# One repeating program per engine in place of a loop with barriers, and two GpSimd subtractions and masks in pieces

**Trace summary.** One profiled execution on the slowest core, in us unless ns is written; L12 is line 12 of the kernel. 1 busy time (PEld: TensorE's weight loads), 2 busy tenths in 40 slices (PEclk: granted clock), 3 DMA queues, 4 the chain that ended last, 5 costly groups with the idle time before them and its releaser, 6 DMA issues. The chain is left out here.

```text
span 3087.4 us, 84336 instructions
## 1 busy us (share of the span) xinstructions
PE 2619.3 (85%) x34975; PEld 1639.9 (53%) x34975; DVE 1971.6 (64%) x4304; ACT 1793.6 (58%) x2803; POOL 1396.2 (45%) x1952
## 2 busy tenths in 40 slices
PE   2769799897989979798897979979797997979877
PEld 0336547364564736556473655737455473645626
DVE  6267584756848476684757658575675847568463
ACT  1246557474665747566474656647465574756645
POOL 2025437262552636346172543717264372625526
PEclk9779899898999989899898989989898998989979
DMA  1000000000000000000000000000000000000000
GB/s 38 1 4 2 9 2 6 5 5 6 2 9 1 6 5 2 9 2 9 2 6 5 2 9 2 6 5 6 5 2 9 2 6 5 2 9 2 9 1 5
DMA packets 21119, 17.14 MB, mean 6 GB/s; under 512 B 1872, under 2 KB 20464, under 8 KB 20592
## 3 DMA queue, kind: packets, MB, share of 16 engines
q1 hardware_dynamic: 20720, 11.28, 1.2%
HBM read 7.08 MB, written 4.19 MB: 4 GB/s over the span
## 5 line engine op out<-in xcount | busy, mean ns | idle before, releaser
L869 POOL TENSOR_TENSOR pl<-scratch,ph 128x256 f16<-128x256 f32 x1280 | 816.2, 670 | 241.4 <-ACT ph L509 240.0
L830 POOL TENSOR_TENSOR km<-front_space,head_rows 96x512 f16<-96x512 f16 x268 | 270.4, 1036 | 1083.9 <-PE scores_a L947 839.6
L860 POOL TENSOR_TENSOR kql<-scratch,kqh 128x512 f16<-128x512 f32 x256 | 289.7, 1157 | 336.7 <-ACT kqh L509 336.7
L1374 ACT ACTIVATE scratch<-scores_b 128x1024 f32<-128x1024 f32 x320 | 327.5, 1024 | 157.0 <-PE scores_b L1156 133.5
L1585 DVE TENSOR_REDUCE tops<-peaks_b 128x2 f32<-128x1024 f32 (+2 forms) x384 | 321.3, 865 | 118.7 <-PE peaks_b L1116 118.5
L1439 DVE TENSOR_REDUCE amin<-peaks_a 128x2 f32<-128x512 f32 (+1 forms) x448 | 307.4, 686 | 115.9 <-PE peaks_a L913 112.3
L1299 ACT ACTIVATE front_space<-scores_a 128x512 f32<-128x512 f32 x448 | 265.8, 593 | 187.5 <-PE scores_a L947 186.6
L909 PE MATMUL peaks_a<-mask_a,identb 128*128 128x512 bf16 x448 | 192.9, 431 | 188.5 <-issue 124.3
L509 ACT ACTIVATE ph<-scratch 128x1024 f16<-128x1024 f32 x320 | 337.9, 1056 | 5.4
L1178 PE MATMUL out_b<-vbh,ph 128*128 128x65 f16 x2560 | 284.8, 194 | 0.0
L1180 PE MATMUL out_b<-vbh,pl 128*128 128x65 f16 x2560 | 284.2, 193 | 0.0
(11 more groups left out here) (319 smaller groups left out, 6930.6 us busy)
## 6 DMA issues: line engine op xcount, KB each, us to landing
x_in<-in_L_attn_a_x SPq DMA_DIRECT2D x17, 256.0 KB, 2.7
out<-x_b SPq DMA_DIRECT2D x16, 256.0 KB, 2.3
kqh<-in_L_attn_b_Wkv SPq DMA_DIRECT2D x1, 1024.0 KB, 5.0
scratch<-in_L_attn_b_Wq SPq DMA_DIRECT2D x1, 512.0 KB
wout<-in_L_attn_b_Wout SPq DMA_DIRECT2D x1, 512.0 KB
scratch<-in_L_attn_a_Wqkv SPq DMA_DIRECT2D x1, 192.0 KB
nv_sb<-in_L_attn_b_null_kv SPq DMA_DIRECT2D x12, 4.0 KB
wproj<-in_L_attn_a_Wproj SPq DMA_DIRECT2D x1, 64.0 KB
```

Of the source, the lines that this page charges most:

```text
L830: nc.gpsimd.tensor_tensor(km[0:ROWS, kt % 3, g * GR:(g + 1) * GR, :], ka4[0:ROWS, g, kt * P:(kt + 1) * P].unsqueeze(1).broadcast_to([ROWS, ...
L860: nc.gpsimd.tensor_tensor(kql[:, a % 8 // 4, pair_of(a), :], raw[:, a % 8, :], kqh[:, a % 8 // 4, pair_of(a), :], ALU.subtract).then_inc(b ...
L869: ins = nc.gpsimd.tensor_tensor(pl[:, f % RING, s], pf[:, f % 3, s], ph[:, f % RING, s], ALU.subtract)
L1374: act.activation(pf[:, f % 3, :], Z1[:], ACT.Exp).then_inc(b_exp, 1)
```

**Starting point.**

- time, median of 3: 3087.91 us
- the profiled execution: its time, its span: 3089.29 us, 3087.4 us
- TensorE (PE) busy: 2619.3 us, 85%
- VectorE (DVE) busy: 1971.6 us, 64%
- ScalarE (ACT) busy: 1793.6 us, 58%
- GpSimd (POOL) busy: 1396.2 us, 45%
- instructions: 84336
- mean granted TensorE clock: 0.922

**Computes.**

```python
x = L0_attn_a_x                                   # (16, 512, 128) f32
x = x + attn_a(layernorm(x), Wqkv, Wproj)         # 16 heads of 8, window 128 + every 64th key, causal
x = x + ffn(layernorm(x), W_r, W_k, W_v, mu_r, mu_k)
x = x + attn_b(layernorm(x), norm_g, norm_b, Wq, Wkv, q_scale, k_scale, null_kv, Wout)
x = x + ffn(layernorm(x), W_r, W_k, W_v, mu_r, mu_k)

# attn_b: q = l2norm(ln(x) @ Wq) * q_scale; k = l2norm([null_k, x @ Wk]) * k_scale   (16 heads of 64)
#         out = softmax(8 q k^T + alibi, causal) @ [null_v, x @ Wv];  return out @ Wout
# ffn:    r = sigmoid(mix(mu_r) @ W_r.T); k = relu(mix(mu_k) @ W_k.T) ** 2;  return r * (k @ W_v.T)
#         mix(mu) = mu * x + (1 - mu) * x shifted by one token
```

**Patch.** The loop and the four programs become one stretch of straight code per engine. Semaphores are no longer cleared: every wait is for a count that includes all sequences before. `woven` repeats the table and starts each stream with a negative count (`LAG`), so that steps of sequences below 0 or above 15 are left out. The tables themselves are new in detail, with the same number of steps of each stream per repetition. Waits that the barrier had made needless (`a_keys`, `va_ready`, `vg_ready`, `x_copied`, `x_stored`, `BK.f_done`) are added. The copy of `x_next` to `x_f` moves from the projection steps of the front to the start of P. `km` and `kql` are made in two instructions of half the width, with one signal after the second.

```diff
+        def woven(engine):
+            count = {c: -LAG[engine][c] for c in STEPS}
+            order = []
+            for c in WEAVE[engine] * (NS + 4):
+                seq, n = divmod(count[c], STEPS[c])
+                count[c] += 1
+                if 0 <= seq < NS:
+                    order.append((c, seq, n))
+            return order
...
+        def at(s, count):
+            return now[0] * each[s.num] + count
...
-                        nc.gpsimd.tensor_tensor(km[0:ROWS, kt % 3, g * GR:(g + 1) * GR, :],
-                                                ka4[0:ROWS, g, kt * P:(kt + 1) * P].unsqueeze(1).broadcast_to([ROWS, GR, P]),
-                                                head_rows[0:ROWS, :].unsqueeze(2).broadcast_to([ROWS, GR, P]),
-                                                ALU.mult).then_inc(a_masked if kt == 3 else a_keys, 1)
+                        for j in range(0, GR, 2):
+                            ins = nc.gpsimd.tensor_tensor(km[0:ROWS, kt % 3, g * GR + j:g * GR + j + 2, :],
+                                                          ka4[0:ROWS, g, kt * P:(kt + 1) * P].unsqueeze(1).broadcast_to([ROWS, 2, P]),
+                                                          head_rows[0:ROWS, j:j + 2].unsqueeze(2).broadcast_to([ROWS, 2, P]),
+                                                          ALU.mult)
+                        ins.then_inc(a_masked if kt == 3 else a_keys, 1)
...
-                            pool.wait_ge(b_nhi, a + 1)
-                            nc.gpsimd.tensor_tensor(kql[:, a % 8 // 4, pair_of(a), :], raw[:, a % 8, :],
-                                                    kqh[:, a % 8 // 4, pair_of(a), :], ALU.subtract).then_inc(b_nlo, 1)
+                            pool.wait_ge(b_nhi, at(b_nhi, a + 1))
+                            for j in range(2):
+                                s = slice(256 * j, 256 * j + 256)
+                                ins = nc.gpsimd.tensor_tensor(kql[:, a % 8 // 4, pair_of(a), s], raw[:, a % 8, s],
+                                                              kqh[:, a % 8 // 4, pair_of(a), s], ALU.subtract)
+                            ins.then_inc(b_nlo, 1)
...
+                        if u == 0:
+                            pe.wait_ge(va_ready, at(va_ready, 1))
+                        if i < 3:
+                            pe.wait_ge(a_keys, at(a_keys, 3 * ((h0 + nh - 1) // GR + 1)))
+                        else:
+                            pe.wait_ge(a_masked, at(a_masked, h0 // GR + 1))
...
-        streams(PROJECT_ONLY, None)
-        streams(FRONT_ONLY, None, load=x[1])
-        with nc.Fori(0, NS - 1) as seq:
-
-            streams(BOTH, seq, load=x[(seq + 2) % NS])
-        streams(BACK_ONLY, NS - 1)
+        streams()
```

**Outcome.** Run time went down by 4.9%.

The changed kernel takes 2936.25 us (median of 4 runs, 2933.70 to 2937.96) beside 3087.41 us for the kernel before (median of 4): ratio 0.9511, 95% interval 0.9494 to 0.9527. 151 us are gained, where 212 us were predicted; the time lies 1.25 us above the upper end of the range.

A forecast was written before the change was run, and what follows sets the result against it. TensorE was taken to bound most of a pass, except at the turn of the loop. Saving 12.5 us at each of 17 turns, 212 us, with GpSimd's extra time at nearly nothing, gave 3088 - 212 = 2876 us, between 2815 and 2935 us.

The forecast's parts named there:

- The stop goes entirely: At the barrier between passes: the stop, 134.9 us in the rows, lies on every engine's path and goes entirely.
- the overlap behind the stop: At the turn, VectorE's layer-norm chain runs while TensorE finishes the pass before: 8.9 us in place of 20, 11 saved.
- The clock: TensorE behind the stop: 6.93 us of work at half clock would take about 3.5 us, up to 3.5 us more saved.
- Nearly nothing reaches the end: GpSimd's masks and low halves in pieces: 47 us more, as much at most for masks; of this nearly nothing reaches the end.
- The rival: New orders give TensorE waits as long as the barrier's, some 95 us of GpSimd on the path: near 3150 us; slower 0.03.

The follow-up runs named there:

- the first cut in the back stream: The changed kernel without three of four tiles of the back stream's second normalisation (statistics and scaling), from the second sequence on: 2916.90 us, ratio 0.9440.

**Why the prediction was right in its direction and wrong in its size.**

**The main cause of the gain is the end of the stop between two passes.** With the loop and the barriers gone, but the old tables and whole GpSimd operations, the kernel took 2966.51 us beside 3087.9 us: 121 of the 151 us. The stop had two parts. With the loop written out as straight code and every barrier kept the kernel took 3031.40 us, so the return of the loop cost 55 us (the stop fell from 8.9 to 5.0 us). The other 66 us are those of the barriers, at which all engines drain, the output store is awaited and the semaphores are cleared; smaller parts of the change are in this figure (waits added, the copy to `x_f` moved, the projections of a 17th input left out) and were not priced.

**"The stop goes entirely" was right of the stop and not of its time.** The prediction took 134.9 us of stops, which 16 of the 17 turns show. Their rows are gone, but with only the loop and the barriers taken away TensorE's idle time fell by 95 us (468.1 to 373.2 us). Some 40 us came back as other waits, 23.6 us of them where TensorE waits for VectorE's reductions of the first attention's peaks (35.4 to 59.0 us).

**The step that failed is the overlap behind the stop.** The prediction took 12.5 us per turn, 212 us in all, of which only 134.9 us were stops. The other 77 us were to come because the layer-norm chain on VectorE could run while TensorE still finished the pass before, with TensorE then 94% busy and in part at a higher clock. Loop and barriers gave 121 us, 7.1 us per turn: 5.4 us per turn or 91 us less than forecast, and less than the stops alone. From the last add to the first copy TensorE was busy for 66% of the time (18.91 of 28.70 us, and 57% before), not for 94%. The chain did not run earlier, because it belongs to the back stream itself (the second attention with its feed-forward): `x_f`, the input of that stream, may be overwritten only when the last add of the sequence before has read it, and the kernel starts the next normalisation only when the second feed-forward is done, as that still uses the back stream's banks and buffers. So add, feed-forward, two normalisations and transposes stand in series between two sequences, barrier or not. In the trace the way from the add to the first copy of a projection shrank from 36.7 to 28.7 us, 6.5 us of it the gap itself (6.94 to 0.47 us). That this stretch of work holds the turn is shown by a pair of cuts: with 3.65 us per pass of normalising left out of the chain the kernel took 2882.07 us, 54 us less, and with 3.56 us per pass left out of the front stream's normalisations, which stand ahead of the turn, 2932.70 us, 3.6 us less. So neither VectorE's load in the whole pass nor TensorE's sum of work holds it. Still open is how much VectorE's other work within the turn adds to the chain: it is busy for 9.01 of 10 us there.

**The clock was counted as a gain of its own and gave little.** Up to 3.5 us per turn were added because TensorE worked at 0.50 behind the barrier. The mean granted clock rose from 0.922 to 0.945, and TensorE's busy time fell by 33.9 us. Some 13 us of that are the projections of the 17th input; the other 21 us, 1.2 us per turn, are an estimate of what the clock gave. At the turn itself TensorE still works at 0.66 and 0.50 in 1400 to 1410 us, where it is short of work as before. By the Trainium skill, "TensorE: Matmul & The Clock Gate", part 1 (the HAM clock gate), the clock follows how busy the array has been; the trace agrees, since it falls to 0.50 at 1385 us too, where no stop is but TensorE had been busy for 2.51 of 5 us.

**GpSimd's pieces were judged rightly as a cost and missed as a gain.** "Nearly nothing reaches the end" was said of their extra time, forecast at up to 95 us; GpSimd's busy time did rise, by 66.7 us, and the pieces made the kernel faster all the same. With both undone it took 2947.62 us, 11 us more; in the old loop, alone, they gave 14 us (3071.75 us). VectorE's four normalising operations on `x_b`, which are in the chain of the turn, take 1076 ns each beside an undivided GpSimd mask of 1036 ns, 650 ns beside pieces of 620 ns, and 341 to 345 ns where GpSimd is idle: 4 x 0.43 = 1.7 us per pass at most. In the old loop they took 19.1 us less in all, a later operation of the same stream 5 us more, and the difference is the gain. The line was in the trace before, in the spread of that one operation.

**The new tables were not priced at all.** They gave 18.5 us: with the old ones the kernel took 2954.79 us.

**The rival did not come.** Waits as long as the barrier's and GpSimd's extra time on the path would have given 3150 us, a figure for which the prediction shows no sum. A mild form of it did: the 40 us of other waits above.

So 121 + 12 + 18.5 us stand in place of 212 us. That the miss is 61 us and not 91 us is luck: the pieces and the tables, which the sum held at nothing, gave back 30 us. The same holds for a sum without the overlap: 134.9 us of stops would have given 2953 us, 17 us above the measured time, and only because those 30 us cover what the stops did not give.

**What to carry to other kernels.**

Taking away a barrier gave back its stop here, less the waits that grew in its place. More can come only if the work behind it depends on nothing of the pass before: look for the buffer or bank that is used again and follow the chain through it before an overlap is added to the sum. A loop's return and the barrier in it are separate costs, and writing the loop out shows the first by itself. To learn whether a chain or an engine's load holds a stretch, cut the same instructions once in the chain and once beside it, and choose the second place within the same stretch, or the load of that stretch stays untested.

**What the runs showed of the hardware.**

The return of a loop over five engines, with what else a loop needs per pass, cost 3.7 us per pass (55 us in 15), with the same barrier in both kernels. By the Trainium skill, "Advanced Engine Details and Errata", Control Flow Timing, an unconditional branch takes about 51 ns and a compare-and-branch about 108 ns. The branch would then be a small part of what the return cost; no run here shows what the rest is.

VectorE's `TENSOR_SCALAR` on float32 in SBUF lasted about as long as the GpSimd instruction beside it: 341 ns with GpSimd idle, 650 ns beside 620 ns, 1076 ns beside 1036 ns (medians). A `TENSOR_TENSOR` with both inputs in SBUF is held up too, while the statistics, with one input, keep their 276 ns. The former in the kernel before, where 31 of its 32 executions find GpSimd idle, and in the changed one, where all 32 stand beside GpSimd:

```profile
L1601 DVE TENSOR_TENSOR nt<-tops,lift x32: 259/261/323, 264.4 to 3029.3; 128x64 f32<-128x64 f32 x32
```

```profile
L1641 DVE TENSOR_TENSOR nt<-tops,lift x32: 257/657/781, 256.6 to 2877.5; 128x64 f32<-128x64 f32 x32
```

The Trainium skill, "GPSIMD Engine Reference", Specifications, says that GpSimd shares its SBUF interfaces with VectorE and contends with instructions in a two-port mode or with two SBUF inputs; the trace agrees, and shows in addition that half as long a GpSimd instruction makes the wait shorter.

One kernel, that with the first cut in the back stream, took from 2913 to 2948 us from execution to execution. In the one that was profiled, passes of about 171 us turn into passes of 174.1 us in which the granted clock dips to 0.74 in one stretch; the mean granted clock was 0.930 in it, and 0.948 to 0.949 in the three executions of 2913 to 2917 us. A cut of 1.8 us per pass could not be read through it, one of 3.65 us could.
